# Scores of eight heads in four row strips at once, one PSUM bank per strip, and the summed values copied by ScalarE

### What does this kernel compute?

```python
x = x + tanh(g_xattn) * attention(layernorm(x), ctx_512, Wq, Wkv_expand, Wout)
x = x + tanh(g_ffn) * experts(layernorm(x), Wr, Wg, Wu, Wd)      # 8 experts, top 2

# attention: qh, kh, vh are (8, 16, 128, 16)
scores = einsum('bhqd,bhkd->bhqk', qh, kh) / sqrt(16)
scores = where(tril, scores, lowest)
out = einsum('bhqk,bhkd->bhqd', softmax(scores), vh) @ Wout.T
```

### Which lines change?

One call of `scores` now makes the products of a pair of groups: four, one in each row strip of 32 rows, back to back, each into a bank of its own (256 of its 512 columns). A group's heads lie in two banks (`head_at`). The wait between two parts is gone. The products of a pair are issued in the step of its first group instead of two steps ahead, and they wait for the exponentials of all groups before. VectorE takes both groups of a pair in the even step. The copy of the summed values (`oT`) goes from VectorE to ScalarE, between the exponentials of a group and the copy of `pT`. The keys and queries of the second half are waited for earlier or at another place.

```diff
@@ -193,8 +193,8 @@
         v_done, v_out = sem("v_done"), sem("v_out")
         xr_done, lT_out, l_back, xr_out, u_done, u_set, tg_set = (
             sem(n) for n in ("xr_done", "lT_out", "l_back", "xr_out", "u_done", "u_set", "tg_set"))
-        strips_done, scores_done, negm_done, exp_done, turned, pT_dve, pT_act, pv_done = (
-            sem(n) for n in ("strips_done", "scores_done", "negm_done", "exp_done", "turned", "pT_dve", "pT_act", "pv_done"))
+        scores_done, negm_done, exp_done, turned, pT_dve, pT_act, pv_done = (
+            sem(n) for n in ("scores_done", "negm_done", "exp_done", "turned", "pT_dve", "pT_act", "pv_done"))
         oT_out, o_back, recip_done, att_done, attT_done, attT_out, oproj_done, x1_done = (
             sem(n) for n in ("oT_out", "o_back", "recip_done", "att_done", "attT_done", "attT_out", "oproj_done", "x1_done"))
         stats2, aggr2, eps2, rstd2_done, shift_done, norm2 = (
@@ -244,6 +244,11 @@
             n = s - lag
             return n // GPB if 0 <= n < NG and n % GPB == 0 else None
 
+        def head_at(n, j):
+
+
+            return ps[:, n % 2 * 2 + j // 2, bass.ts(j % 2, P)]
+
         def pT_on_dve(n):
 
             return n % GPB == 2
@@ -506,9 +511,17 @@
                     if n == 1:
                         values(1)
                     for j in range(GH):
-                        op = nc.scalar.activation(prob[:, n % 2, j * P:(j + 1) * P], ps[:, n % 4, j * P:(j + 1) * P], ACT.Exp,
+                        op = nc.scalar.activation(prob[:, n % 2, j * P:(j + 1) * P], head_at(n, j), ACT.Exp,
                                                   bias=negm[:, n % 4, j:j + 1], scale=-1.0)
                     op.then_inc(exp_done, 1)
+                b = block_due(s, OUT_LAG)
+                if b is not None:
+                    act.wait_ge(pv_done, GPB * b + GPB)
+                    if b >= 1:
+                        act.wait_ge(o_back, b)
+                    else:
+                        act.wait_ge(l_back, 1)
+                    nc.scalar.copy(oT[:, :], ps[:, 6, :]).then_inc(oT_out, 1)
                 n = group_due(s, PT_LAG)
                 if n is not None and not pT_on_dve(n):
                     act.wait_ge(turned, n + 1)
@@ -635,7 +648,7 @@
             dve.wait_ge(in_mask, 16)
 
             def largest(n):
-                dve.wait_ge(scores_done, n + 1)
+                dve.wait_ge(scores_done, n // 2 + 1)
                 if n >= 4:
                     dve.wait_ge(exp_done, n - 3)
                 b = n // GPB
@@ -645,7 +658,7 @@
 
 
                 for j in range(GH):
-                    head = ps[:, n % 4, j * P:(j + 1) * P]
+                    head = head_at(n, j)
                     op = nc.vector.tensor_tensor_reduce(head, head, mask, rstd_x[:, b, :], LARGEST, ALU.add, ALU.min,
                                                         negm[:, n % 4, j:j + 1])
                 op.then_inc(negm_done, 1)
@@ -671,19 +684,10 @@
                 dve.wait_ge(stats2, b + 1)
                 nc.vector.bn_aggr(mv[:, b, :], stat[:, b, :]).then_inc(aggr2, 1)
 
-            largest(0)
             for s in range(NG):
-                n = group_due(s, -1)
-                if n is not None:
-                    largest(n)
-                b = block_due(s, OUT_LAG)
-                if b is not None:
-                    dve.wait_ge(pv_done, GPB * b + GPB)
-                    if b >= 1:
-                        dve.wait_ge(o_back, b)
-                    else:
-                        dve.wait_ge(l_back, 1)
-                    nc.vector.tensor_copy(oT[:, :], ps[:, 6, :]).then_inc(oT_out, 1)
+                if s % 2 == 0:
+                    largest(s)
+                    largest(s + 1)
                 b = block_due(s, ATT_LAG)
                 if b is not None:
                     dve.wait_ge(o_back, b + 1)
@@ -899,27 +903,17 @@
                                           start=True, stop=True)
                 mm.then_inc(v_done, 1)
 
-            def strips(first, part):
-
+            def scores(first):
+
+                if first >= 2:
+                    pe.wait_ge(exp_done, first)
                 b, c = first // GPB, first % GPB // 2
-                for i in range(2):
-                    rows = slice(STRIP * (2 * i + part), STRIP * (2 * i + part) + STRIP)
+                for r in range(4):
+                    rows = slice(STRIP * r, STRIP * r + STRIP)
                     key = kb[rows, c, b % 2, :, bass.ts(b // 2, P)]
-                    mm = nc.tensor.matmul(ps[:, (first + i) % 4, 2 * P * part:2 * P * part + 2 * P].rearrange("p (h k) -> p h k", h=2),
+                    mm = nc.tensor.matmul(ps[:, r, 0:2 * P].rearrange("p (h k) -> p h k", h=2),
                                           qT[rows, c, bass.ts(b, P)], key, start=True, stop=True)
-                    if part == 1:
-                        mm.then_inc(scores_done, 1)
-                if part == 0:
-                    mm.then_inc(strips_done, 1)
-
-            def scores_first(first):
-                if first >= 4:
-                    pe.wait_ge(exp_done, first - 2)
-                strips(first, 0)
-
-            def scores_rest(first):
-                pe.wait_ge(strips_done, first // 2 + 1)
-                strips(first, 1)
+                mm.then_inc(scores_done, 1)
 
 
             pe.wait_ge(in_q, 32)
@@ -941,30 +935,25 @@
             pe.wait_ge(in_xT[0], 16)
             first_queries(0)
             keys(1)
-            pe.wait_ge(k_act, 2)
-            pe.wait_ge(k_dve, 2)
+            pe.wait_ge(k_act, 4)
+            pe.wait_ge(k_dve, 4)
             pe.wait_ge(q_act, 1)
-            scores_first(0)
-            scores_rest(0)
+            scores(0)
             first_queries(1)
             values(0)
 
             for s in range(NG):
-                pair = group_due(s, -2)
-                if pair is not None and pair % 2 == 1:
+                pair = group_due(s, 0)
+                if pair == 0 or pair % 2 == 1:
                     pair = None
                 if pair is not None:
-                    if pair == 2:
-                        pe.wait_ge(k_act, 4)
-                        pe.wait_ge(k_dve, 4)
-                        pe.wait_ge(q_act, KC)
                     if pair == NG // 4:
                         pe.wait_ge(q_dve, 1)
                     if pair == NG // 2:
                         pe.wait_ge(q_dve, 2)
                     if pair == 3 * NG // 4:
                         pe.wait_ge(q_act, KC + 1)
-                    scores_first(pair)
+                    scores(pair)
                 n = group_due(s, TURN_LAG)
                 if n is not None:
                     pe.wait_ge(exp_done, n + 1)
@@ -977,8 +966,6 @@
                     for j in range(GH):
                         mm = nc.tensor.transpose(ps[:, 4 + n % 2, j * P:(j + 1) * P], prob[:, n % 2, j * P:(j + 1) * P], identf)
                     mm.then_inc(turned, 1)
-                if pair is not None:
-                    scores_rest(pair)
                 n = group_due(s, PV_LAG)
                 if n is not None:
                     b, g = n // GPB, n % GPB
@@ -994,6 +981,7 @@
                 if s == 0:
                     pe.wait_ge(u_set, 1)
                     values(1)
+                    pe.wait_ge(q_act, KC)
                     more_queries(1)
                 elif s == 1:
                     pe.wait_ge(v_out, 2)
```

### What did one profiled run look like?

The page is one execution under the profiler, slowest core; times in us unless marked ns, Lnnn a source line. Parts: engine busy times, 40 slices in busy tenths (PEclk is TensorE's granted clock), DMA queues, the critical chain, the costliest instruction groups (busy, mean ns, idle before and its releaser), DMA issues.

```text
span 187.5 us, 3903 instructions
## 1 busy us (share of the span) xinstructions
PE 156.1 (83%) x1103; PEld 110.0 (59%) x1103; DVE 111.0 (59%) x477; ACT 96.2 (51%) x288; POOL 122.9 (66%) x154
## 2 busy tenths in 40 slices
PE   7299999999998989898791889999999999992000
PEld 7164577555555656565551448888888888881000
DVE  0107764978989889898968715445545445530291
ACT  2005475686687878786742315544554454551140
POOL 5004939799898988989703276677877868435071
PEclk9957999999999999999998589999999999999555
DMA  5789200082402350601000133223332333112792
GB/s 153 256 241 380 93 2 3 0 267 74 135 35 88 113 176 24 199 0 31 28 28 28 33 112 104 67 95 102 112 113 87 98 101 102 67 59 86 246 342 84
DMA packets 13348, 20.45 MB, mean 109 GB/s; under 512 B 1872, under 2 KB 8016, under 8 KB 13328
## 3 DMA queue, kind: packets, MB, share of 16 engines
q1 hardware_dynamic: 9120, 11.87, 19.6%
q0 software_dynamic: 2208, 6.03, 10.3%
q10 hardware_dynamic: 2000, 2.31, 3.5%
HBM read 15.09 MB, written 5.11 MB: 108 GB/s over the span
## 4 chain that ended last, share of the span: by engine, by line
PE 63%; DVE 18%; DMA 10%; issue 4%; POOL 1%; ACT 1%; ACTq 0%; SPq 0%; DVEq 0%
PE ps L1125 9%; PE ps L1126 8%; PE ps L1127 8%; PE ps L908 8%; DVE ps L649 5%; PE ps L882 5%; DMA first_weights<-Wo 4%; PE ps L1046 4%; PE ps L978 4%; DMA kb<-yout 3%; PE ps L1158 3%; PE ps L1136 3%; PE ps L991 2%; PE ps L877 2%; DVE negm L649 2%
## 5 line engine op out<-in xcount | busy, mean ns | idle before, releaser
L649 DVE CUSTOM_DVE_ANT_0 ps<-ps,cst,rstd_x 128x128 f32<-128x128 f32 x128 | 37.2, 353 | 5.1 <-PE ps L908 5.1
L509 ACT ACTIVATE prob<-ps,negm 128x128 f32<-128x128 f32 x128 | 37.1, 391 | 0.5 <-DVE negm L649 0.5
L431 POOL DMA_INDIRECT yout<-stage,idx x23 | 22.7, 986 | 13.3 <-ACT stage L575 8.2
L423 POOL DMA_INDIRECT qT<-xnd,idx x23 | 22.4, 974 | 9.2 <-issue 4.3
L378 POOL TENSOR_TENSOR W<-stage,W 128x512 fp32r<-128x512 f32 x18 | 22.8, 1269 | 1.4
L837 DVE TENSOR_TENSOR nrm<-ps,prob 128x256 f32<-128x256 f32 x23 | 9.8, 425 | 22.0 <-ACT prob L563 22.0
L908 PE MATMUL ps<-kb,qT 32*128 32x256 f32 x128 | 22.4, 426 | 0.4 <-ACT prob L509 0.3
L563 ACT ACTIVATE prob<-ps 128x256 f32<-128x256 f32 x23 | 8.8, 384 | 22.6 <-PE ps L1127 22.6
L1125 PE MATMUL ps<-W,xgT 128*128 x46 | 20.1, 437 | 0.0
L978 PE MATMUL ps<-cst,prob 128*128 128x128 f32 x124 | 19.5, 279 | 0.0
L375 POOL TENSOR_TENSOR W<-stage,one 128x512 fp32r<-128x512 f32 x18 | 18.7, 1039 | 0.0
(11 more groups left out here) (151 smaller groups left out, 328.4 us busy)
## 6 DMA issues: line engine op xcount, KB each, us to landing
stage<-Wgu SPq DMA_DIRECT2D x6, 512.0 KB, 4.0
stage<-Wd SPq DMA_DIRECT2D x6, 256.0 KB, 4.1
stage<-xT SPq DMA_DIRECT2D x2, 512.0 KB, 5.4
W<-Wgu SPq DMA_DIRECT2D x2, 512.0 KB, 6.4
xnd<-nrm SPq DMA_DIRECT2D x8, 128.0 KB, 2.2
kb<-yout SPq DMA_DIRECT2D x4, 256.0 KB, 4.8
kb<-yout ACTq DMA_DIRECT2D x4, 256.0 KB, 5.2
xs<-x SPq DMA_DIRECT2D x2, 256.0 KB, 6.2
```

Of the source, the lines that this page charges most:

```text
L423: nc.gpsimd.indirect_dma_start(xg[:, t % SLOTS, :], None, xnd, bass.IndirectOffsetOnAxis(ap=idx[:, 0, t:t + 1], axis=0)).then_inc(xg_in[t ...
L431: nc.gpsimd.indirect_dma_start(yout, bass.IndirectOffsetOnAxis(ap=idx[:, 1, t:t + 1], axis=0), ys[:, t % SLOTS, :], None).then_inc(y_sent[ ...
L509: op = nc.scalar.activation(prob[:, n % 2, j * P:(j + 1) * P], ps[:, n % 4, j * P:(j + 1) * P], ACT.Exp, bias=negm[:, n % 4, j:j + 1], sca ...
L649: op = nc.vector.tensor_tensor_reduce(head, head, mask, rstd_x[:, b, :], LARGEST, ALU.add, ALU.min, negm[:, n % 4, j:j + 1])
```

### How fast was the old version?

| | before |
|---|---|
| median of 3 runs | 188.7 us (186.45 to 189.32) |
| the profiled execution | 189.28 us, span 187.5 us |
| busy in the span: TensorE / VectorE / ScalarE / GpSimd | 156.1 / 111.0 / 96.2 / 122.9 us |
| mean granted clock of TensorE | 0.927 |
| the masking and largest of scores, all 128 heads | from 18.9 to 90.5 us |
| 70 to 75 us: TensorE / VectorE / ScalarE busy | 5.00 / 4.28 / 4.20 us, clock 1.00 |
| 75 to 80 us: TensorE / VectorE / ScalarE busy | 4.53 / 4.33 / 3.83 us, clock 1.00 |
| 95 to 100 us: TensorE / VectorE / ScalarE busy | 3.39 / 3.77 / 1.31 us, clock 1.00 |
| 100 to 105 us: TensorE / VectorE / ScalarE busy | 1.70 / 4.18 / 1.06 us, clock 0.72 |
| chain that ended last, by engine | TensorE 63%, VectorE 18%, DMA 10% |

### What was expected?

It took a closed chain of waits between TensorE, VectorE and ScalarE as the bound, 11.5 instead of 8.6 us a block. Some 17 us for six steady blocks and 5 for the first two, added to 188.7, gave 211 us, range 201 to 222.

### Did it help?

Slower: a run takes 12.7% more time than it did.

The changed kernel takes 212.51 us (median of 4 runs, 209.88 to 212.7), the kernel before 188.16 us (186.45 to 189.32): a ratio of 1.1267, with a 95% interval of 1.1212 to 1.1322. The profiled execution's span went from 187.5 to 210.6 us.

A forecast was written before the change was run, and what follows sets the result against it.

The forecast's parts named there:

- Direction and place: Whole kernel: slower, chance 0.93, with six steady attention blocks losing some 17 us and the first two about 5.
- the freed work: Steady attention: TensorE gets back about 1.2 us a block from four strips at once, VectorE its 0.68 us copy.
- a loop: Steady attention: scores wait for the last exponential of the pair before; a block takes 11.5 instead of 8.6 us.
- What follows the attention: After the attention: keeps its length but starts later, since the chain runs through TensorE.
- the ring: Steady attention: scores, largest, exponentials and handing over between engines wait in turn, 4.7 us a pair before the copies' delays.
- way to a faster kernel: Attention: VectorE and ScalarE hide the waits, a pair takes 3.9 us, the kernel about 183 us; faster given 0.03.
- The loop's terms: Steady block: 5.2 us for its first pair and 6.3 for its second, 11.5 together.
- The first pair's sum: Scores 0.8, largest 1.2 and 1.1, exponentials 1.2, handing over 0.4: 4.7 us; the pT copy's delay makes it 5.2.
- The clock: TensorE: if its clock falls in the new waits, the kernel ends above the range, 222 us.
- The beginning: First two attention blocks, where queries and values fill TensorE in between: they lose about 5 us.
- The copy: Second pair of a block: summed values' copy on ScalarE stands behind the first exponentials, TensorE waits in order; 6.3 us.

### Why was the prediction right, and which of its steps were off?

**Main cause.** Scores are no longer made ahead. In the kernel before, one pair of groups was read while TensorE wrote the next; the change gives all four banks to one pair, so that scores follow the last exponentials of the pair before and then every engine waits for the one ahead of it. The changed scores alone, with the copy left on VectorE behind the pair, took 210.26 us, and the whole change 212.51, against 188.16 before. Only taking the lead away, with two strips in two parts, a wait between them, and the banks of before, took 229.94 us. The other part alone, the copy by ScalarE, took 0.9929 times before, at most a small gain.

**Direction and place: right.** The prediction said that the freed work would not count because the change closes a loop that is longer than TensorE's own work, and that the steady attention would pay. It did: a block went from 8.5 to 12.1 us, and six such blocks make 21.5 of the 23.1 us by which the span grew. What follows the attention kept its length as predicted: 76.8 us from the first product of the experts to the end, before 76.7.

**What the loss is made of.** Two runs with the changed scores price it. With idle products that kept TensorE's clock up in its wait, the kernel took 202.2 us: 10.3 us are the clock's. With the copy placed ahead of the pair's scores, so that TensorE waits for it no more and the clock also stays at 1.00 in the steady blocks, it took 196.24: the wait for the copy together with the clock's fall is 16.3 us. The 8.1 us between that and the kernel before are what the ring still costs when neither happens: 10.0 us a block, with no engine busy for more than 7.73.

**Freed work: right in size for the scores, and not on the way to the end.** Four strips at once were put at 0.8 us in place of twice 0.70; they took 0.71 at full clock, 1.4 us a block less where 1.2 were expected. The Trainium skill says on its page "TensorE: Matmul & The Clock Gate", in "Part 3: Packing small matmuls — row/col tiling", that products in different groups of 32 rows run at the same time, with a measured speedup of 3.07 for four of them, 512 columns wide. This trace agrees that they run at the same time, as four take 0.71 us where two took 0.70; the factor itself no run here shows. TensorE's busy time in a block, in which calls that follow each other at once overlap, fell only from 8.1 to 7.45 us in the kernel with the copy ahead of the pair's scores, where the clock held, and it waited the more. The prediction's way to a faster kernel, in which the loop is hidden, was priced at 3.9 us a pair, which does not follow from its figures: 1.2 us off a block of 8.59 leaves 3.7 a pair. No pair that was read with four strips at once came below 4.75.

**The loop's terms: too large at full clock.** The first pair of a block was put at 5.2 us and the second at 6.3, 11.5 together. With the clock kept up by idle products, the pairs took 4.75 and 5.91 us, and a block 10.67. The first pair's sum counted the largest of both groups and a handing-over for each step; in the trace its chain goes through the first group's exponentials and the copy of `pT` instead, while VectorE finishes the second group beside them.

**The clock: the step that failed.** The prediction worked all its terms out at full clock and said that a falling clock would carry the time above the range, 222 us. The clock did fall, in the very course of the loop that the prediction expected: TensorE stood still for 2.5 us in a block, and in the stretch of 4.8 us behind it had a granted clock of 0.64; a call of scores took 1.24 us there in place of 0.71. The block became 12.1 us, and still the time stayed inside the range, because other terms had been put too high by nearly as much. The Trainium skill says on its page "TensorE: Matmul & The Clock Gate", under "Loop structure matters more than you think", that the order of a loop, and the waits in it, decide whether TensorE stays at full clock; the runs agree, since ten idle products a block kept it at 1.00 and were worth 10.3 us, and the copy placed ahead of the pair's scores kept it there in the steady blocks without them.

**The beginning: a term that was not there.** Some 5 us were put down for the first two blocks. The first copy of summed values came at 39.5 us, as before at 39.6, so the steps up to it lost nothing, and neither did the keys and queries that the change waits for earlier, which no run tests alone. From 20 to 30 us TensorE is busy 9.71 of the 10 us with queries, keys and values as well; from 30 to 40 us it is busy only 6.66, before 9.69, and why the copy still came no later is not shown. That the steady blocks were 3.6 instead of 2.9 us longer made up for it. So the closeness of the sum, 211 us, to 212.51 is luck in part: 5 us for the beginning and about 5 us in six blocks (11.5 against 10.67 at full clock) were too much, and the 10.3 us of the clock were left out.

**The copy: right that TensorE waits for it, wrong that ScalarE is the reason.** The prediction let TensorE wait for it behind ScalarE's exponentials. It waited 2.51 us, but 2.49 with the copy on VectorE behind the pair, and with scores a pair ahead the kernel with the copy on ScalarE took 186.94 us, no more than before. What counts is that the copy comes behind work on scores that TensorE has only just issued.

### What carries over to other kernels?

Packing more products into one pass of TensorE can take up the buffers that let it work ahead; add the length of the ring from one call to the next (scores, largest, exponentials, copies in each engine's order) and compare that with the busiest engine's time, not with the work that was saved. In a closed ring put what TensorE waits for into the slots in which another engine idles: moving one copy ahead of the work that depends on the newest scores gave back 16.3 of 24.4 us. Price TensorE's terms at the clock that the new waits will leave it, and test that price by idle products in the wait.

### What did the runs show of the hardware that had not been expected?

With one wait of 2.5 us in a block of 11.7 us, in which TensorE was busy for 8.6 us, the granted clock fell in each of the five steady blocks from 50 to 108 us, to a mean of 0.85 or 0.86 over the block, and the loss from it (10.3 us) was larger than what the ring costs by itself (8.1 us). Where the scores took longer and the same kind of wait stayed, the clock over a block was 0.62, and it came to 14.7 us. With the copy moved ahead of the pair's scores TensorE was idle for 2.55 us of a block of 10.0 us as well, but no single wait for another engine was longer than 1.0 us, and the clock stayed at 1.00.
